# Forming the experts' activation on GpSimd in two operations instead of on VectorE in one

**Profiler page.** The page is one execution under the profiler, slowest core; times in us unless marked ns, Lnnn a source line. Parts: engine busy times, 40 slices in busy tenths (PEclk is TensorE's granted clock), DMA queues, the critical chain, the costliest instruction groups (busy, mean ns, idle before and its releaser), DMA issues.

```text
span 2666.3 us, 46678 instructions
## 1 busy us (share of the span) xinstructions
PE 2526.7 (95%) x14248; PEld 1996.6 (75%) x14248; DVE 1362.1 (51%) x4751; ACT 1227.8 (46%) x3555; POOL 805.0 (30%) x1288
## 2 busy tenths in 40 slices
PE   8899999999999999999768999999999999999997
PEld 4778878888788888788546777777777777777776
DVE  1444345434454445443345666656666655666655
ACT  1322223222232223222277666667666666666652
POOL 2112111111122112111213444444344444444444
PEclk9999999999999999999879999999999999999998
DMA  4321122111222113211612323122323122232101
GB/s 145 107 83 57 47 80 96 59 61 46 86 91 64 48 56 107 68 48 48 173 38 62 74 64 73 43 64 69 73 64 73 38 69 69 64 73 64 48 25 40
DMA packets 129304, 183.81 MB, mean 69 GB/s; under 512 B 11490, under 2 KB 80227, under 8 KB 129124
## 3 DMA queue, kind: packets, MB, share of 16 engines
q1 hardware_dynamic: 102308, 93.80, 14.2%
q0 software_dynamic: 26816, 87.94, 10.1%
HBM read 110.56 MB, written 71.14 MB: 68 GB/s over the span
## 4 chain that ended last, share of the span: by engine, by line
PE 31%; ACT 8%; DVE 7%; issue 4%; POOL 1%; DVEq 0%; ACTq 0%; DMA 0%; POOLq 0%
PE p_mmp L56 6%; PE p_mmp L58 6%; PE p_mmp L57 6%; ACT post_probs L1272 5%; DVE post_probs L1355 3%; PE p_trp L1163 3%; PE p_mmp L1187 2%; PE p_mmp L1185 2%; PE p_scores L1150 2%; PE p_trp L1120 2%; ACT post_qT L1288 1%; PE p_trp L1167 1%; ACT post_hT_hi L1239 1%; PE p_trp L1174 1%; ACT post_pT L1258 1%
## 5 line engine op out<-in xcount | busy, mean ns | idle before, releaser
L1272 ACT ACTIVATE post_probs<-post_probs,post_shift 128x154 f32<-128x154 f32 x1024 | 418.3, 411 | 128.9 <-DVE post_shift L1358 123.1
L580 ACT ACTIVATE attn_pT_hi<-a_trp 128x512 fp32r<-128x512 f32 (+3 forms) x160 | 84.9, 531 | 529.7 <-PE a_trp L507 529.7
L1355 DVE CUSTOM_DVE_ANT_0 post_probs<-p_scores,post_mask_row 128x154 f32<-128x154 f32 x1024 | 253.5, 314 | 65.7 <-PE p_scores L1150 58.9
L56 PE MATMUL scores<-attn_xT_hi,attn_qT_lo 128*128 128x512 f32 (+3 forms) x640 | 230.5, 360 | 9.3 <-issue 4.8
L58 PE MATMUL scores<-attn_xT_hi,attn_qT_hi 128*128 128x512 f32 (+3 forms) x640 | 230.8, 361 | 0.0
L57 PE MATMUL scores<-attn_xT_lo,attn_qT_hi 128*128 128x512 f32 (+3 forms) x640 | 230.5, 360 | 0.0
L56 PE MATMUL a_mmp<-attn_v_hi,attn_pT_lo 128*128 128x512 f32 x544 | 223.2, 410 | 2.2 <-DVE attn_pT_lo L651 2.2
L58 PE MATMUL a_mmp<-attn_v_hi,attn_pT_hi 128*128 128x512 f32 x544 | 214.2, 394 | 0.0
L57 PE MATMUL a_mmp<-attn_v_lo,attn_pT_hi 128*128 128x512 f32 x544 | 213.0, 392 | 0.0
L659 DVE CUSTOM_DVE_ANT_0 attn_probs<-scores,attn_alibi 128x512 f32<-128x512 f32 (+3 forms) x160 | 97.8, 611 | 195.3 <-PE scores L58 189.8
L1272 ACT ACTIVATION_READ_ACCUMULATOR post_probs<-post_probs,post_shift 128x1 f32 x1024 | 192.6, 188 | 0.0
(11 more groups left out here) (247 smaller groups left out, 6576.2 us busy)
## 6 DMA issues: line engine op xcount, KB each, us to landing
attn_x_in<-xT_tiles_in SPq DMA_DIRECT2D x64, 256.0 KB, 3.2
attn_res<-x_rows_in POOLq DMA_DIRECT2D x64, 256.0 KB, 3.3
x<-attn_res POOLq DMA_DIRECT2D x64, 256.0 KB, 2.4
x1T_hi<-attn_x1T_hi POOLq DMA_DIRECT2D x64, 256.0 KB, 2.9
x1T_lo<-attn_x1T_lo POOLq DMA_DIRECT2D x64, 256.0 KB, 3.2
post_x1T_hi<-x1T_hi SPq DMA_DIRECT2D x64, 256.0 KB, 5.0
post_x1T_lo<-x1T_lo SPq DMA_DIRECT2D x64, 256.0 KB, 7.2
post_x_res<-x SPq DMA_DIRECT2D x64, 256.0 KB, 2.7
```

The lines of the kernel that those rows point to most:

```text
L56: pe.matmul(out, ll, rh, start=start, stop=False, skip_group_check=skip)
L580: act.activation(pT[m % 2][0][:, 0:w], trp[bank_of("tr", kind, key)][:, 0:w], ACT.Copy) \
L1272: act.activation(head, head, ACT.Exp, bias=shift[:, at % 2, j:j + 1], scale=float(DH) ** -0.5, accum_out=row_sum[:, at % 2, j:j + 1]).then ...
L1355: dve.tensor_tensor_reduce(probs[n % 2][:, j, :], scores[:, j % 4, at:at + CTX], mask_row[:], 1.0, CUT, ALU.add, ALU.max, row_max[:, j:j + ...
```

**Timings so far.**

| what | value |
|---|---|
| time, median of 3 runs | 2669.77 us (2664.48 to 2672.23) |
| the profiled execution's own time | 2667.76 us |
| its span in the profile | 2666.3 us |
| mean granted TensorE clock | 0.984 |
| TensorE busy over the span | 2526.7 us (95%) |
| VectorE, ScalarE, GpSimd busy over the span | 51%, 46%, 30% |
| TensorE busy between 1600 and 2500 us | 868.62 of 900 us, granted clock 1.00 |
| GpSimd and VectorE busy in the same stretch | 384.58 and 551.64 us |

**Computes.**

```python
V = jnp.einsum('bsh,dh->bsd', x, Wv) + bv
Vf = V.reshape(-1, DV)
r = Vf @ Wg.T + bg
pv = jnp.einsum('epd,nd->nep', Wp, Vf)
c = jnp.sqrt(jnp.sum(pv * pv, axis=-1)) / np.sqrt(P)
s = _ln(r, g_r, b_r) + jax.nn.sigmoid(alpha) * _ln(c, g_c, b_c)
topv, sel = jax.lax.top_k(s, K)                  # E, INNER, P, K = 8, 32, 8, 2
w = jax.nn.softmax(topv, axis=-1)
for e in range(E):
    h = jax.nn.silu(Vf @ W1[e].T + b1[e])
    out = h @ W2[e].T + b2[e]
    we = jnp.sum(jnp.where(sel == e, w, 0.0), axis=-1)
    delta = delta + out * we[:, None]
return (Vf + delta).reshape(V.shape)
```

**Modification.** The activation leaves VectorE, where it was one operation, (tanh + 1) * gate, and is done by GpSimd as tanh * gate, written over `hid`, and then + gate. The second operation waits for the first on a semaphore of its own. Nothing else moves: the step `silu` stands at the same place of the schedule, behind `moments`. On GpSimd it thus comes behind the power that gives `rstd_g` and ahead of the low part of `oT.3`.

```diff
+        gated_ready = sem("gated_ready")
...
+                    elif what == "silu":
+                        pool.wait_ge(tanh_ready, m + 1)
+                        h, g = hid[:, :, 0:E * INNER], gate[:, :, E + E * PV:GW]
+                        pool.tensor_tensor(h, h, g, ALU.mult).then_inc(gated_ready, 1)
+                        pool.wait_ge(gated_ready, m + 1)
+                        pool.tensor_tensor(h, h, g, ALU.add).then_inc(silu_ready, 1)
...
-                def activate_hidden():
-
-                    dve.wait_ge(tanh_ready, m + 1)
-                    h = hid[:, :, 0:E * INNER]
-                    dve.scalar_tensor_tensor(h, h, 1.0, gate[:, :, E + E * PV:GW], ALU.add, ALU.mult)                        .then_inc(silu_ready, 1)
-
...
-                    elif what == "silu":
-                        activate_hidden()
```

**Predicted.** The prediction took TensorE, busy 868.62 of 900 us in the loop, as the bound, so idle stretches are mostly paid. It added 27 us over 14 turns and 5 us at the end, less a little absorbed: 2669.8 + 30 = 2700 us, range 2682 to 2718.

**Outcome.** Run time went up by 1.3%.

The changed kernel takes 2703.21 us (2702.04 to 2704.73, 4 runs) and the kernel before 2669.12 us. The ratio is 1.0128, with a 95% interval of 1.0114 to 1.0142: 34 us slower.

What follows compares the result with a forecast made beforehand.

Steps and rivals of the forecast that it cites:

- the main step of the prediction: Output projection at 14 loop turns: TensorE stalls, takes back part, and about 1.9 us reach scores and maskings, 27 us in all.
- GpSimd's price: The two added GpSimd operations of 1024 columns per group: 2.3 us each, 4.6 us in all.
- The length of the stall: TensorE's wait at the output projection for the low part of oT.3: start near 2119.2 instead of 2116.40, 2.8 us.
- VectorE's saving: VectorE loses a 1.22 us operation per group, but the next already waited 0.30 us for TensorE: gain about zero.
- The end: Body before the last: GpSimd's step for the output's spread, and the kernel's end, come 4 to 5 us later.

**Why the time was right and the main step of the prediction was wrong.**

**The main cause.** The change put 4.8 us of GpSimd work just ahead of VectorE's rank operations (the chain of short ones that normalises the gate's scores and ranks the experts), and pushed GpSimd's following operations onto them. In these traces a rank operation with two operands in SBUF that starts while one of these GpSimd operations (208 to 1024 columns) runs does not end before it: each of the four ended 0.04 to 0.09 us after one. At the turns read, four rank operations that took 1.24 us together before take 3.40 us, and the masking of `scores.2` starts 11.75 us after GpSimd's power for `rstd_g` instead of 9.6 to 10.3, and a turn of the loop takes 82.67 us instead of 80.71. With nothing added to the kernel before but one GpSimd addition of 1.89 us on those ranks, and TensorE's start untouched, a turn took 82.46 us and the kernel 2690.18 us against 2667.13. With the activation still on GpSimd but started behind the ranks, a turn took 80.51 us and the kernel 2670.78 us.

The Trainium skill, in "SBUF — State Buffer", section "Who interferes with whom", says: "A DVE instruction with two SBUF inputs contends with a GpSimd instruction that reads SBUF". By that rule the rank operations wait and the maskings, with one input in PSUM, do not, and the traces agree: 1.24 us instead of 0.21 us for the one, 0.32 us in either case for the other. They agree for GpSimd operations of 208 columns and more: beside a GpSimd power of one column, a VectorE product with two SBUF inputs took 0.19 us and was not held.

**The step that failed** said that TensorE stalls at the output projection, takes back 0.8 us of it and passes the rest on to the scores and maskings, 1.9 us at each of 14 turns. The stall is there, 1.84 us long, but it is not what sets the turn. TensorE was busy 868.62 of 900 us, and still most of an idle stretch put on it was not paid. With TensorE alone made equally late (8 products of 512 columns, `wo.0` at 7.81 us after the power instead of 5.86), the masking of `scores.3` started at 18.48 us and a turn took 0.48 us longer. In the changed kernel that masking starts at 19.7 us at the earliest, 1.2 us later than TensorE alone put it. At six of the 12 turns it stands 8.0 us behind the masking of `scores.2`, as in the kernel before: VectorE's own chain sets it. At the other six the granted clock fell to 1.2 GHz behind the stall, the masking stands 8.3 us behind, and the turn took 82.72 to 82.77 us instead of 82.58 to 82.61. With the activation moved behind the low part of `oT.3`, for which the output projection waits, TensorE no longer waited there, and the kernel took 2736.19 us. The forecast of 1.9 us a turn met the measured 1.96 us by luck: two separate delays happened to have nearly the same size. The stall alone would have cost 5.8 us at the 12 turns, 1.3 us at the first and 1.9 us at the last, as measured with TensorE late; with the 5.3 us of the end that is 14 us (an estimate), not 34.

The last turn is an exception. It lost 0.9 us in the changed kernel, 1.9 us with TensorE alone late, and nothing with the one GpSimd addition on the ranks alone. With the activation behind the low part, where TensorE did not wait, it lost 4.1 us. Which of the two delays set it in the changed kernel stays open.

**What could have been seen.** The trace of the kernel before already showed VectorE held by short GpSimd operations: the product with the gains, one of the rank operations, started inside a GpSimd operation of 0.61 us, took 0.61 us itself and ended 0.08 us after it, and the neighbours of the same shape, just before and after it, took 0.21 and 0.23 us. In the other direction, the power for `rstd_g` took 2.54 us beside VectorE's activation (1.22 us) and 1.64 us once that was gone, 0.9 us less. The prediction followed the semaphores and did not ask which VectorE operations would run beside the added 4.8 us.

**GpSimd's price was right.** Forecast was 2.3 us an operation from 1.92 us (one broadcast operand) and 1.28 us for 512 columns of two full operands; measured were 2.39 and 2.36 us. The Trainium skill, in "GPSIMD Engine Reference", section "Instruction dispatch", puts the floor of a two-input loop at about 2.5 cycles an element; at that page's 1.2 GHz this gives an estimate of 2.1 us for 1024 columns, and the trace's 2.39 us lies above it.

**The length of the stall** was forecast as 2.8 us and measured as 1.84 us. The power ahead of it became 0.9 us shorter, which the forecast left out.

**VectorE's saving was right to be taken as zero.** The operation behind the removed one waited 0.30 us for TensorE before and 1.42 us after.

**The end** was forecast as 4 to 5 us and cost 5.3 us. GpSimd's step for the output's spread comes 3.93 us later in the last body but one, and VectorE waits 6.46 us for what follows it:

```profile
2662.60 1.66 POOL L1098 TENSOR_TENSOR post_rstd_g<-post_spread_g,post_minus_half 128x8 f32<-128x8 f32 x1 [1.51 <-DVE post_spread_g L1414]
2664.24 2.40 POOL L1071 TENSOR_TENSOR post_hid<-post_hid,post_gate 128x1024 f32<-128x1024 f32 x1
2666.71 2.40 POOL L1073 TENSOR_TENSOR post_hid<-post_hid,post_gate 128x1024 f32<-128x1024 f32 x1
2669.07 0.19 POOL L1058 TENSOR_TENSOR post_spread_y<-post_mo_y,post_eps 128x1 f32<-128x1 f32 x1
```

```profile
2669.94 0.55 DVE L1351 TENSOR_SCALAR post_y<-post_y,post_mo_y,post_rstd_y 128x512 f32<-128x512 f32 x1 [6.46 <-POOL post_rstd_y L1061]
```

Of the 5.3 us, 3.75 us lie behind this power. The other 1.53 us lie just ahead of it, in the body where the activation of the group before meets the ranks, whose last operation starts 9.24 us after that body's `rstd_g` instead of 5.74: the first two of these ranks took 2.42 and 2.44 us instead of 0.23 us each. No run took the two apart from the rest of that body, so that reading is argued from the timelines only.

**What to carry to other kernels.**

Moving an elementwise operation to an idle GpSimd need not be free for VectorE: list which VectorE operations with two SBUF operands will start while it runs, and count each as lasting until the GpSimd operation ends, however few columns it has itself. Here the same two operations cost 2.0 us a turn where they met such a chain, 4.6 us where they met more of it (about 0.9 us of that, an estimate, by TensorE's lower clock), and nothing where they ran beside operations that read PSUM. And when a stall and a slowed chain meet at the same consumer, only the later of them sets the time: a total that comes out right does not confirm the path it was summed along.

**What the runs showed of the hardware that was not expected.**

A hold lasts until the GpSimd operation ends: with the activation behind the low part, two GpSimd operations of 1024 columns ran back to back, and two VectorE operations of 64 columns took 1.83 and 2.46 us and ended 0.08 and 0.09 us after them.

It has limits. In the kernel before, VectorE's activation started 0.17 us ahead of GpSimd's power and kept its 1.22 us at all 16 groups; it was the power that took longer. And GpSimd's power of one column did not hold a product of 32 columns with two SBUF operands, which ran inside it in 0.19 us.

```profile
1562.63 0.56 POOL L1081 TENSOR_TENSOR post_rstd_a<-post_spread_a,post_minus_half 128x1 f32<-128x1 f32 x1
1562.90 0.19 DVE L1448 TENSOR_TENSOR post_weight<-post_rank,post_den 128x32 f32<-128x32 f32 x1
```

Nor does it need two tensors in SBUF. A `tensor_scalar` of 8 columns, with one, took 0.50 us and ended 0.02 us after a GpSimd multiplication; elsewhere it took 0.17 us. That happened at 13 of its 128 executions in the kernel before.

```profile
1564.71 1.92 POOL L1071 TENSOR_TENSOR post_hid<-post_hid,post_half_w 128x1024 f32<-128x1024 f32 x1
1566.15 0.50 DVE L1358 TENSOR_SCALAR post_shift<-post_row_max 128x8 f32<-128x8 f32 x1
```

The granted TensorE clock fell to 1.2 GHz during the output projection at six of the 12 turns of the changed kernel, right behind the wait for the low part. The views by stretch of the two, first at the turn of 2131.72 us and then at that of 2214.45 us (columns: stretch, length, busy time and instructions of PE, PEld, DVE, ACT and POOL, granted clock, DMA share, GB/s):

```profile
2139.50:2142.90 3.40, 3.40 (x8) 2.66 (x9) 3.16 (x9) 0.23 (x1) 0.93 (x2) 0.53 0.00 0
...
2222.20:2225.60 3.40, 3.38 (x15) 2.80 (x16) 3.15 (x9) 0.23 (x1) 0.96 (x2) 1.00 0.00 0
```

TensorE ran 8 products in the first stretch and 15 in the second, behind idle times of 1.85 and 1.84 us. It cost 0.1 to 0.2 us a turn here: the first of these turns took 82.73 us, and the turns at 1801.22 and 1883.80 us, whose projections ran at full clock, 82.58 us each. In the kernel with the activation behind the low part it fell at all 12 turns, later in the turn, and cost about 0.9 us each (an estimate, the 8.9 us between the two maskings less the 8.0 of before): there the masking of `scores.3` waited 0.83 us for TensorE.
